# Attention values times probabilities as two K = 64 products, with the low f16 part made by GpSimd

## The edit

- `attend`: for each tile of 128 keys two products instead of one, each over 64 keys (half of the array's rows) and 128 columns of queries. Keys 0 to 63 go with the tile's own queries into bank 7, keys 64 to 127 with the queries 64 further on into bank 4. The zeroed copies of the probabilities go, and ScalarE copies all transposed probabilities.
- A head's result: ScalarE copies bank 4 (`half_out`), VectorE adds bank 7 to it (`output_sum`), ScalarE makes the high f16 part (`output_high`), GpSimd the low one (`output_low`).
- The small products of the router and the index lists, which had bank 4, go to bank 5 ahead of the transposes (`small_products`, `small_out`).

```diff
@@ TensorE
+            def small_products(h):
+                for t in tiles_at(FOLLOW_AT, h - 2):
+                    upto(pe, pt_rd, h - 1)
+                    router(t, ps[5][:, 0:E1 + 1]).then_inc(lg5_ps, 1)
+                if 0 <= h - CHUNK0 < NCHUNK:
+                    c = h - CHUNK0
+                    seen(pe, picked, c)
+                    upto(pe, pt_rd, h - 1)
+                    for i in range(CHUNK):
+                        last = pe.matmul(ps[5][:, 0:XW], ohlo1[:, c % 2, i], ohcol[:, c % 2, i], start=(i == 0), stop=(i == CHUNK - 1),
+                                         skip_group_check=True)
+                    last.then_inc(lg5_ps, 1)
...
             def turn_probs(h):
                 upto(pe, pn_done, h)
-                upto(pe, pt_rd[0], h - 1)
-                upto(pe, pt_rd[1], h - 1)
+                upto(pe, pt_rd, h - 1)
+                for t in tiles_at(FOLLOW_AT, h - 2):
+                    pe.wait_ge(lg5_rd, router_at(t))
+                if 0 <= h - CHUNK0 < NCHUNK:
+                    pe.wait_ge(lg5_rd, chunk_at(h - CHUNK0))
...
             def attend(h):
                 n, gg, hh = h // GH, h // GH % 2, h % GH
-                upto(pe, ot_rd, h - 1)
-                upto(pe, pt_rd[0], h)
-                upto(pe, pt_rd[1], h)
+                upto(pe, ot_sum, h - 1)
+                upto(pe, pt_rd, h)
+                low, high = slice(0, WIN), slice(WIN, P)
+                mine, behind = ps[7], ps[4].rearrange("p (a n) -> p a n", n=WIN)
+                turned = pT.rearrange("p (a n) -> p a n", n=WIN)
                 for k in range(TPB):
-                    n = min(KW, SEQ - k * P)
-                    last = pe.matmul(ps[7][:, k * P:k * P + n], vv[gg][:, k, hh * DH:(hh + 1) * DH], probs[:, k * KW + WIN:k * KW + WIN + n],
+                    v = slice(hh * DH, (hh + 1) * DH)
+                    pe.matmul(mine[:, k * P:(k + 1) * P], vv[gg][low, k, v], pT[low, k * P:(k + 1) * P],
+                              start=(k == 0), stop=(k == TPB - 1), skip_group_check=True)
+                    at = slice(2 * k + 1, 2 * k + 3) if k < TPB - 1 else slice(0, 2 * TPB, 2 * TPB - 1)
+                    last = pe.matmul(behind[:, at], vv[gg][high, k, v], turned[high, at],
                                      start=(k == 0), stop=(k == TPB - 1), skip_group_check=True)
                 last.then_inc(ot_ps, 1)
...
                 if h + 2 < NH:
                     project(h + 2)
+                small_products(h)
@@ ScalarE
-                nc.scalar.activation(pT[:, :, 2], ps[5][:, :].rearrange("p (t s n) -> p t s n", t=TPB, s=2)[:, :, 1], ACT.Copy).then_inc(pt_rd[0], 1)
+                nc.scalar.activation(pT, ps[5][:, :], ACT.Copy).then_inc(pt_rd, 1)
...
+            def half_out(h):
+                upto(act, ot_ps, h)
+                upto(act, ot_sum, h - 1)
+                nc.scalar.activation(half_sum, ps[4][:, :], ACT.Copy, scale=UP_X).then_inc(ot_parts, 1)
...
-                upto(act, ot_ps, h)
-                nc.scalar.activation(oT[gg][:, 0, hh], ps[7][:, :], ACT.Copy, scale=UP_X).then_inc(ot_hi, 1)
+                upto(act, ot_sum, h)
+                nc.scalar.activation(oT[gg][:, 0, hh], head_sum, ACT.Copy).then_inc(ot_parts, 1)
...
                 if h:
-                    output_high(h - 1)
+                    half_out(h - 1)
                 if h + 1 < NH:
                     exponentials(h + 1, (h + 1) % 2)
+                if h:
+                    output_high(h - 1)
                 probs_out(h)
@@ VectorE
-            def probs_out(h):
-                upto(dve, pt_rd[0], h)
-                upto(dve, ot_ps, h - 1)
-                a = ps[5][:, :].rearrange("p (t s n) -> p t s n", t=TPB, s=2)
-                nc.vector.tensor_tensor(pT[:, :, 0:2], a[:, :, 0].unsqueeze(2).to_broadcast([P, TPB, 2, WIN]),
-                                        sides[:, :].unsqueeze(1).unsqueeze(3).to_broadcast([P, TPB, 2, WIN]), ALU.mult).then_inc(pt_rd[1], 1)
-
-            def output_low(h):
-                gg, hh = h // GH % 2, h % GH
-                seen(dve, ot_hi, h)
-                nc.vector.scalar_tensor_tensor(oT[gg][:, 1, hh], ps[7][:, :], UP_X, oT[gg][:, 0, hh], ALU.mult, ALU.subtract)\
-                    .then_inc(ot_rd, 1)
...
+            def output_sum(h):
+                upto(dve, ot_rd, h - 1)
+                seen(dve, ot_parts, 2 * h)
+                nc.vector.scalar_tensor_tensor(head_sum, ps[7][:, :], UP_X, half_sum, ALU.mult, ALU.add).then_inc(ot_sum, 1)
...
+                small_out(h)
                 if h + 1 < NH:
                     masked(h + 1)
+                if h:
+                    output_sum(h - 1)
...
                 for n, q in quarters_at(h):
                     if q % 2:
                         add_output(n, q // 2)
-                if h:
-                    output_low(h - 1)
...
                 if h + 1 < NH:
                     inverse(h + 1)
-                probs_out(h)
@@ GpSimd
+            def output_low(h):
+                gg, hh = h // GH % 2, h % GH
+                seen(pool, ot_parts, 2 * h + 1)
+                nc.gpsimd.tensor_tensor(oT[gg][:, 1, hh], head_sum, oT[gg][:, 0, hh], ALU.subtract)\
+                    .then_inc(ot_rd, 1)
...
                 if h + 1 < NH:
                     normalized(h + 1, (h + 1) % 2)
+                if h:
+                    output_low(h - 1)
```

More of the change, by code:

```diff
@@ L44 @@
 XSLOTS = XT * P
-KW = P + WIN
 UP_X, UP_W = 16.0, 256.0
@@ L64, in constants @@
     c["pid"] = s[:, None]
-    c["sides"] = np.stack([s >= WIN, s < WIN], 1)
     c["order"] = K0 * (T - HT * (s[:, None] // E0) - np.arange(HT)[None, :])
@@ L122, in build @@
         pid = sb("pid", [P, 1])
-        sides = sb("sides", [P, 2])
         ident_bf = sb("ident_bf", [P, P], BF16)
@@ L309, in build @@
         pt_ps = loop_sem("pt_ps", "pe", 1, AHEAD)
-        pt_rd = [loop_sem("pt_rd0", "act", 1, AHEAD), loop_sem("pt_rd1", "dve", 1, AHEAD)]
+        pt_rd = loop_sem("pt_rd", "act", 1, AHEAD)
+        ot_sum = loop_sem("ot_sum", "dve", 1, AHEAD)
         ot_ps = loop_sem("ot_ps", "pe", 1, AHEAD)
-        ot_rd = loop_sem("ot_rd", "dve", 1, AHEAD)
-        ot_hi, picked = sem("ot_hi"), sem("picked")
+        ot_rd = loop_sem("ot_rd", "pool", 1, AHEAD)
+        ot_parts, picked = sem("ot_parts"), sem("picked")
         op_ps = loop_sem("op_ps", "pe", 1, AHEAD)
@@ L427, in build @@
         ri = R6.take(P, TPB)
-        pT = R6.take(P, TPB, 3, WIN)
-        probs = pT.rearrange("p t s n -> p (t s n)")
+        pT = R6.take(P, SEQ)
+        head_sum = R6.take(P, SEQ)
+        half_sum = R6.take(P, SEQ)
         oT = [R6.take(P, 2, GH, SEQ, dt=F16) for _ in range(2)]
-        R6.at += 3 * TPB * (KW - P)
         R6_gap = R6.at
@@ L614, in added, with router_at, chunk_at @@
             return Z_ADDED + 16 * (ADDS * (t // TPB - 1) + k + 1)
+        def router_at(t):
+            return t - TPB + 2
+        def chunk_at(c):
+            return router_at(NT) + c
         def tiles_at(table, h):
@@ L710, in _ @@
             sp.dma_start(back, io["back"].rearrange("(c p) n -> p c n", p=P)).then_inc(w0_in, 16)
-            for t, name in ((ident[:, :], "ident"), (tri[:, :], "tri"), (iota[:, :], "iota"), (pid[:, :], "pid"), (sides[:, :], "sides"), (order, "order"), (norm_w[:, :], "norm_w")):
+            for t, name in ((ident[:, :], "ident"), (tri[:, :], "tri"), (iota[:, :], "iota"), (pid[:, :], "pid"), (order, "order"), (norm_w[:, :], "norm_w")):
                 sp.dma_start(t, io[name]).then_inc(consts_in, 16)
@@ L1105, in scores @@
                 upto(pe, sm_done, h - 1)
[L1106 to L1113, removed]
                 upto(pe, rope_done, 2 * h + 1)
@@ L1561, in _ @@
                     act.drain().then_inc(exp_done, 1)
+            half_out(NH - 1)
             output_high(NH - 1)
@@ L1697, in _ @@
             nc.vector.scalar_tensor_tensor(nmr, nmr, -0.5, rstd, ALU.mult, ALU.mult)
-            dve.wait_ge(consts_in, 16 * 11)
+            dve.wait_ge(consts_in, 16 * 10)
             nc.vector.tensor_scalar(factors16[:, 0], factors, UP_W, None, ALU.mult)
@@ L1968, in masked @@
                 upto(dve, pe_done, h - 1)
[L1969 to L1974, removed]
                 for q in range(TPB):
@@ L1985, in inverse, with small_out @@
                 nc.vector.reciprocal(ri, rs).then_inc(rs_done, 1)
-            def probs_out(h):
-                upto(dve, pt_rd[0], h)
-                upto(dve, ot_ps, h - 1)
-                a = ps[5][:, :].rearrange("p (t s n) -> p t s n", t=TPB, s=2)
-                nc.vector.tensor_tensor(pT[:, :, 0:2], a[:, :, 0].unsqueeze(2).to_broadcast([P, TPB, 2, WIN]),
-                                        sides[:, :].unsqueeze(1).unsqueeze(3).to_broadcast([P, TPB, 2, WIN]), ALU.mult).then_inc(pt_rd[1], 1)
-            def output_low(h):
-                gg, hh = h // GH % 2, h % GH
-                seen(dve, ot_hi, h)
```

(22 more changed lines are left out.)

## The program it belongs to

```python
scores = jnp.einsum('bhqd,bhkd->bhqk', Q, K) / math.sqrt(DH)
attn = jax.nn.softmax(scores + mask[None, None], axis=-1)   # key j in (i - 64, i]
out = jnp.einsum('bhqk,bhkd->bhqd', attn, V)
out = out.transpose(0, 2, 1, 3).reshape(b, l, H * DH)
out = _lora_proj(out, wo, oA, oB, lora_scale)
```

## The kernel as it stood

| | before |
|---|---|
| time, median of 3 runs | 1165.36 us (1164.13 to 1165.7) |
| profiled execution, its own time | 1166.67 us |
| its span | 1164.9 us |
| PE (TensorE matmul) busy | 1006.4 us, 86% |
| DVE (VectorE) busy | 853.9 us, 73% |
| ACT (ScalarE) busy | 667.6 us, 57% |
| POOL (GpSimd) busy | 541.8 us, 47% |
| 500 to 600 us: PE, DVE, ACT, POOL | 98.89, 72.40, 74.03, 41.72 us |
| 700 to 800 us: PE, DVE, ACT, POOL | 100.00, 93.94, 66.53, 47.76 us |

### Profiler output for the unedited kernel

How to read it: one execution, slowest core, us unless ns; L and a number is a source line. 1 busy time by engine, 2 the same in 40 slices (tenths; PEclk the granted TensorE clock), 3 DMA queues, 4 the chain that set the end, 5 groups by cost and what they waited for, 6 DMA issues and landing times.

```text
span 1164.9 us, 22277 instructions
## 1 busy us (share of the span) xinstructions
PE 1006.4 (86%) x6773; PEld 658.4 (57%) x6773; DVE 853.9 (73%) x2247; ACT 667.6 (57%) x1738; POOL 541.8 (47%) x532
## 2 busy tenths in 40 slices
PE   4957888846799999999999999999788899997775
PEld 2635533324455666666666666666645688863343
DVE  4887446846598779778678999999747877764466
ACT  1832333424667865877866667666547777752222
POOL 0478455520665465543444445445221455525463
PEclk9988988966999999999999999999998999998997
DMA  9988698768564456121111010110277355543232
GB/s 340 343 236 296 161 277 268 237 227 274 78 143 98 119 109 146 35 73 42 58 49 38 37 37 6 83 37 1 62 221 199 115 144 147 142 105 96 82 106 88
DMA packets 97023, 155.99 MB, mean 134 GB/s; under 512 B 12272, under 2 KB 67312, under 8 KB 94096
## 3 DMA queue, kind: packets, MB, share of 16 engines
q1 hardware_dynamic: 77184, 115.42, 30.6%
q0 software_dynamic: 19728, 39.21, 15.4%
HBM read 104.84 MB, written 45.02 MB: 129 GB/s over the span
## 4 chain that ended last, share of the span: by engine, by line
PE 56%; DVE 14%; ACT 8%; issue 7%; DVEq 4%; DMA 3%; POOL 3%; another core or an unknown queue 1%; POOLq 1%; ACTq 1%; SPq 0%
PE ps L1087 9%; PE ps L1256 6%; PE ps L1150 5%; PE ps L1100 5%; PE ps L1138 5%; PE ps L1118 3%; ACT arena L1508 2%; PE ps L1274 2%; PE ps L901 2%; PE ps L1219 2%; PE ps L984 2%; PE ps L1202 2%; DVE arena L2244 2%; PE ps L1128 1%; PE ps L1246 1%
## 5 line engine op out<-in xcount | busy, mean ns | idle before, releaser
L2331 POOL TENSOR_TENSOR arena<-arena 128x512 f32<-128x512 f32 x128 | 175.5, 1432 | 112.3 <-ACT arena L1485 111.9
L1087 PE MATMUL ps<-arena 128*128 128x512 f16 x768 | 177.7, 381 | 1.3 <-ACT arena L1485 1.3
L2336 POOL TENSOR_TENSOR arena<-arena 128x512 f32<-128x512 f32 x64 | 66.5, 1040 | 177.1 <-DVE arena L1985 177.1
L2373 POOL DMA_INDIRECT wvo<-xn_d,idx x79 | 75.7, 958 | 116.4 <-PE ps L1246 98.2
L1087 PEld LDWEIGHTS ps<-arena 128*128 128x128 f16 x768 | 75.1, 98 | 93.6 <-ACT arena L1485 3.5
L1508 ACT ACTIVATE arena<-arena 128x128 f32<-128x128 f32 x256 | 99.1, 390 | 40.2 <-DVEq L1980 40.2
L1484 ACT ACTIVATE arena<-ps 64x512 f32<-64x512 f32 x128 | 76.0, 594 | 52.5 <-DVE arena L1953 48.9
L1150 PE MATMUL ps<-wvo,arena 128*128 128x256 f16 x768 | 95.7, 276 | 5.2 <-DVE s_sb L2005 2.6
L1100 PE MATMUL ps<-wvo,arena 128*128 128x512 f16 x384 | 94.5, 383 | 5.8 <-ACT arena L1494 2.7
L1953 DVE TENSOR_TENSOR arena<-ps,wvo 128x512 f32<-128x512 f32 x128 | 84.8, 684 | 19.3 <-PE ps L1087 19.2
L1138 PE MATMUL ps<-arena 128*128 128x192 f32 (+1 forms) x512 | 94.1, 327 | 2.4 <-DVE arena L1991 2.4
(11 more groups left out here) (295 smaller groups left out, 2243.7 us busy)
## 6 DMA issues: line engine op xcount, KB each, us to landing
arena<-wqk_d SPq DMA_DIRECT2D x16, 1024.0 KB, 5.6
arena<-in_wgu SPq DMA_DIRECT2D x32, 384.0 KB
y_d<-wvo SPq DMA_DIRECT2D x79, 128.0 KB
z_d<-wvo SPq DMA_DIRECT2D x8, 1024.0 KB, 4.2
z_d<-wvo SPq DMA_DIRECT2D x2, 4096.0 KB, 27.1
arena<-in_wdn SPq DMA_DIRECT2D x32, 192.0 KB
arena<-z_d SPq DMA_DIRECT2D x12, 512.0 KB, 4.2
arena<-z_d POOLq DMA_DIRECT2D x12, 512.0 KB
```

What stands on the lines that cost most here:

```text
L1087: last = pe.matmul(ps[s][:, :], wqk[gg][:, s * DC + c, w, hh * DH:(hh + 1) * DH], hx[bb][:, :, x, c * P:(c + 1) * P], start=(c == 0 and w ...
L2331: nc.gpsimd.tensor_tensor(qk_s[:, s], qk_s[:, s], sin, ALU.mult).then_inc(sin_done, 1)
```

## Measured

Run time went up by 6.2%.

The kernel became slower: 1240.04 us, the median of 10 runs (1231.81 to 1244.97), against 1166.42 us (10 runs); the ratio is 1.062, 95% interval 1.0589 to 1.0652. That is 72 us of about 1165, and the trace has nearly all of it in the attention loop: from TensorE's first projection to its last one 537 us pass before (285.7 to 822.7 us) and 601 us after (288.7 to 889.8 us). So the first heads already stand ahead of 340 us; the scores of the first one start at 300.8 us before.

What follows compares the result with a forecast made beforehand. The prediction took TensorE to bound the attention loop, one head taking about 8.05 us. Its sum was 1165.4 - 14 + 21 + 10 - 4 + 2 = 1180 us, range 1163 to 1199, slower at 0.77.

Steps and rivals of the forecast that it cites:

- the product takes 1.1 us, 0.3 us less a head: Attention loop, values times probabilities on TensorE: 1.1 us expected instead of 1.39, 0.3 us less on some 48 heads, 14 us.
- GpSimd's low part comes 1.4 us late at a group's first quarter: Output quarters on TensorE: the first of a group waits 1.4 us for GpSimd's subtraction, 15 times, adding 21 us.
- the transposes wait 0.6 to 0.7 us each: In 15 heads building index lists, transposes wait until VectorE has read the small product from their bank, adding 10 us.
- the waits overlap, which took 4 us off: About 4 us of the quarters' wait and the transposes' wait overlap, subtracted from the sum.
- The 2 us for the last head's tail: After the last head: its longer tail adds 2 us.
- VectorE's saved pass and ScalarE's longer one fall into idle time: In the attention loop, VectorE's saved pass and ScalarE's longer pass fall into idle time; no term in the sum.

## Review

### Why the prediction was wrong, step by step

The forecast was slower, 1180 us with 1163 to 1199; it came to 1240. The direction held, the size did not.

The main cause: GpSimd's new pass, which makes the low f16 part of each head's result. It costs twice. TensorE waits for it at the first output quarter of a group of four heads (13 waits, 32.2 us of idle time); with the low part unread and so not waited for, the kernel took 1217.4 us, 19 us less by the ratio. And with the pass in GpSimd's queue, VectorE is late: with TensorE's three new waits taken away (the low part unread, VectorE making the router's rows ahead of its sum and reading the small products first) the kernel took 1185.9 us, and with the pass left out besides 1163.8 us, 24 us less by the ratio and level with the kernel before. Together 43 of the 72 us, the 19 measured with the other waits in place and the 24 with all three gone.

- That the product takes 1.1 us, 0.3 us less a head: the 1.1 us came exactly (1.10, from 1.39), so the row halves do run side by side. The gain a head was half as large, 0.15 us (7.90 against 8.05 us), since the transposes behind the product went from 0.44 to 0.59 us. The term was mis-sized: at most 64 times 0.15, 10 us, and even that is only reached where nobody waits.
- That GpSimd's low part comes 1.4 us late at a group's first quarter, 15 times, 21 us: the mechanism was right, the size too small: 13 waits of 2.5 us in the mean, 32.2 us of idle time, and 19 us of time given back when the wait went. Single waits reached 6.0 us, behind VectorE passes as long as the 3.73 us one shown below.
- That in the 15 heads that build index lists the transposes wait 0.6 to 0.7 us each until VectorE has read the small product, 10 us: the mechanism was right, and the sum came in part by luck, from 10 waits of 1.06 us and one of 0.9, 11.5 us of idle time. With VectorE reading the small products first the wait went, and the kernel took 1228.9 us, 8 us less by the ratio.
- That the waits overlap, which took 4 us off: not seen. Taken away one by one, TensorE's three new waits (the two above and the one of the next point) gave back 41 us, together 48. The 2 us for the last head's tail were not measured apart.
- Not in the prediction: VectorE's sum stands ahead of the low part of the router's rows, and itself waits for ScalarE. In the 12 heads that turn rows the values wait for those rows, 19.3 us in all. With the rows put ahead of the sum again the kernel took 1220.0 us, 14 us less by the ratio. The prediction saw the moved sum, followed it to the reciprocal, and did not ask who else waits behind it.
- The step that failed hardest: that VectorE's saved pass and ScalarE's longer one fall into idle time. It counted passes and took every pass of VectorE at its old length. GpSimd's pass had a price for VectorE: with it, a compare of 128x80 took 831 ns in the mean in place of 531; without it (and without the three waits) 552 ns. The scaling of 128x256 just ahead of the addition to x, 425 ns alone, took about 1220 ns beside the new pass, 9 times of 12. The addition itself takes 425 ns alone. The timeline of the kernel after, 350 to 362 us, has the addition beside two of GpSimd's sine passes (L2358), which the kernel before has too, and the scaling (L1917) beside the new pass (L2369):

```profile
347.85 3.73 DVE L1919 TENSOR_TENSOR x_sb<-x_sb,arena 128x256 f32<-128x256 f32 x1
348.25 3.04 POOL L2358 TENSOR_TENSOR arena<-arena 128x512 f32<-128x512 f32 x2
...
356.18 1.44 POOL L2369 TENSOR_TENSOR arena<-arena 128x512 f16<-128x512 f32 x1
...
356.68 1.22 DVE L1917 SCALAR_TENSOR_TENSOR arena<-arena 128x256 f32<-128x256 f32 x1
```

The addition lasted until both passes were over, the scaling until the new pass was. Passes of VectorE that read PSUM did not change: its cosine products take 683 ns before and 681 after. The Trainium skill, "SBUF — State Buffer", section "Who interferes with whom", says that GpSimd shares one pair of SBUF ports with VectorE as an exclusive lock, which VectorE's instructions with two SBUF inputs or in a 2-port mode (tensor_scalar can be) run into, and those with at most one SBUF input outside these modes do not. These rows agree with it: 425 against 3730 ns for an addition of two SBUF operands, 683 against 681 ns for a product that reads PSUM.

By the ratios, the three waits together gave back 48 us and the pass 24, 72 in all, which is the whole loss. What the faster product should still bring beyond that, up to 10 us, is not seen in the time; in the kernel without the waits and the pass, heads that do other work of VectorE's are still slower than before (the slowest took 10.58 us in the place of 9.18), and which of the moved passes does it stays open. Open too is how much of the 24 us is the new pass's own overlap with VectorE and how much comes from the sine passes behind it, which it pushes back.

### What to carry to other kernels

An idle engine is not a free one: before a pass is given to GpSimd, look at which VectorE passes with SBUF operands will run beside it, and at who waits behind GpSimd's own queue, since the pass comes last in it. When an instruction that waits is moved ahead in an engine's order, go through everything behind it and ask who waits for each; here two of three new waits on TensorE went when a few lines of VectorE's order were moved, though for one of them another wait came up elsewhere. In a loop bound by one engine at nearly 100%, a gain of 0.15 us a head is gone with a single wait of 1.4 us in every ninth one.

### What the runs showed of the hardware

- Two products over 64 rows each, on the two halves of the array's rows and into two banks, run side by side: 16 instructions of 128 columns in f32 took 1.10 us, about 69 ns each, while one instruction's own record is 270 ns long. The two of a pair start within 0.01 us of each other, and a pair follows every 0.11 us, which is the pace of one full-array transpose of 128 columns before (four in 0.44 us). TensorE's timeline of the kernel after, 628 to 634 us:

```profile
627.79 0.27 PE L1154 MATMUL ps<-arena 64*128 64x128 f32 x1
627.80 0.27 PE L1157 MATMUL ps<-arena 64*128 64x128 f32 x1
627.90 0.27 PE L1154 MATMUL ps<-arena 64*128 64x128 f32 x1
627.91 0.27 PE L1157 MATMUL ps<-arena 64*128 64x128 f32 x1
```

- What follows the row halves took longer: four transposes went from 0.44 to 0.59 us when the product ahead of them became one of row halves. That the change of shape is the reason is argued, as no run changed it alone. The Trainium skill, "TensorEngine Tiling (Array Packing)", section "Key Properties", says that a change of the tiling mode drains the array, and that tiles work in parallel; the 0.59 us and the 1.10 us agree with it.
- TensorE's clock made some waits dearer. A wait of 5.99 us was followed by an output quarter of 2.74 us, where one behind no wait has 1.47 us in the timelines, so at the lower of the two levels, 1.2 GHz; the granted clock of that stretch (340 to 365 us) was 0.86, where the kernel before has 1.00. The timeline of the kernel after, 357 to 361 us:

```profile
357.67 2.74 PE L1169 MATMUL ps<-wvo,arena 128*128 128x256 f16 x12 [5.99 <-POOL arena L2369]
```
